# Receiver lines as 16-bit integers, smaller transfers in the edge stage, and straight gather loops

### Which function is being tuned?

```python
# layer 0: scores0 and messages0
att = jnp.einsum('mhd,mhd->mh', Q[receivers], K[senders]) / np.sqrt(DK)
...
msg = att[..., None] * V[senders]
agg = jax.ops.segment_sum(msg, receivers, num_segments=N)
# layer 1: edges1
ip1 = jnp.einsum('eum,eum->eu', p1[edge_dst], p1[edge_src]) / 3.0
s0 = jnp.concatenate([pd0, pd0, ip1], axis=-1)
...
w = ssp(edge_attr @ W_f1) @ W_f2 * (ssp(s0 @ W_s1) @ W_s2)
w1, w2, w3, w4 = jnp.split(w, 4, axis=-1)
x0e, x1e = split_irreps(x[edge_src])
out0 = w1 * x0e * sh0[:, None] + w4 * (jnp.einsum('eum,em->eu', x1e, sh1) / jnp.sqrt(3.0))
out1 = w2[:, :, None] * x0e[:, :, None] * sh1[:, None, :] + w3[:, :, None] * x1e * sh0[:, None, None]
out = jax.ops.segment_sum(merge_irreps(out0, out1), edge_dst, num_segments=N)
# the mixer of layer 1, its first half inside edges1
q_, k_ = jax.nn.relu(q) + scale, jax.nn.relu(k) + scale
kv = jnp.einsum('bnhe,bnhf->bhef', k_, v)
k_sum = jnp.sum(k_, axis=1)
```

### Which lines change?

Receiver lines come as 16-bit integers, in `edges1` for four tiles in four buffers (before: eight tiles in two buffers), and the edge attributes likewise for four tiles in three buffers. The node tile of the mixer is loaded, and its queries are stored, in halves; the node tile has two buffers. The gather and lead indices of all 416 tiles are loaded once. VectorE's mixer step comes after the message of its tile, and the step of tile 15 comes after that of tile 14. The loops of `scores0` and `messages0` are written out for every engine, and an increment of a semaphore that nothing waits for is gone.

```diff
 def scores0 / messages0
-        s_go = s.sem("go")
...
-                        pool.sem_inc(s_go, 1)
                         pool.indirect_dma_start(
...
-                passes(pool, SN, body)
+                written_out(SN, body)
...
 def experts0
-        line, junk = s.sb("line", [P, 2, EH, P], I32), s.sb("junk", [P, 2, P])
+        line, junk = s.sb("line", [P, 2, EH, P], I16), s.sb("junk", [P, 2, P])
...
-                sources = io["src_rows"].rearrange("p t -> (p t)")
+                sources = io["src_lines"]
...
 def edges1
-        xT, q, key = s.sb("xT", [P, D]), s.sb("q", [P, D]), s.sb("key", [P, D])
+        G, GA, DH2 = 4, 3, D // 2
+        xT, q, key = s.sb("xT", [P, 2, D]), s.sb("q", [P, D]), s.sb("key", [P, D])
...
-        ig, il = s.sb("ig", [P, 2, 2, EH], I32), s.sb("il", [P, 2, EH], I32)
-        attr = s.sb("attr", [HID, 2, EH * P])
-        line = s.sb("line", [P, 2, EH, P], I32)
+        ig, il = s.sb("ig", [P, 2, ET], I32), s.sb("il", [P, ET], I32)
+        attr = s.sb("attr", [HID, GA, BW])
+        line = s.sb("line", [P, G, B, P], I16)
...
             @block.sync
-                def body(b):
-                    for h in range(2):
-                        cols = bass.ds((2 * b + h) * EH * P, EH * P)
-                        need(sp, s_prod, EU * (b - 1) + EH * (h + 1))
-                        sp.dma_start(ig[:, h, 0, :], io["src_ix"][b, :, EH * h:EH * (h + 1)]).then_inc(s_ig[h], 16)
-                        sp.dma_start(ig[:, h, 1, :], io["dst_ix"][b, :, EH * h:EH * (h + 1)]).then_inc(s_ig[h], 16)
-                        need(sp, s_h, 4 * (b - 1) + 2 * (h + 1))
-                        sp.dma_start(attr[:, h, :], io["attr"][:, cols]).then_inc(s_attr[h], 16)
-                        need(sp, s_same, 4 * (b - 1) + 2 * (h + 1))
-                        mine = sources[(2 * b + h) * EH * P:(2 * b + h + 1) * EH * P].partition_broadcast(P)
-                        sp.dma_start(line[:, h].rearrange("p t n -> p (t n)"), mine).then_inc(s_line[h], 16)
-                        if h == 1:
-                            node(b)
-                        for r in range(R):
-                            need(sp, s_add[r], 16 * (EU // R * (b - 1) + EH // R * (h + 1)))
-                        sp.dma_start(il[:, h, :], io["lead_ix1"][:, bass.ds(EU * b + EH * h, EH)]).then_inc(s_il[h], 16)
+                def line_in(g):
+                    need(sp, s_same, g - G + 1)
+                    mine = io["src_lines"][BW * g:BW * (g + 1)].partition_broadcast(P)
+                    sp.dma_start(line[:, g % G].rearrange("p t n -> p (t n)"), mine).then_inc(s_line[g % G], 16)
+                def attr_in(g):
+                    need(sp, s_h, g - GA + 1)
+                    sp.dma_start(attr[:, g % GA, :], io["attr"][:, BW * g:BW * (g + 1)]).then_inc(s_attr[g % GA], 16)
+                def node_in(n, h):
+                    need(sp, s_px, PX * (n - 2) + 3)
+                    cols = slice(DH2 * h, DH2 * (h + 1))
+                    sp.dma_start(xT[:, n % 2, cols], io["xhT"][n][:, cols]).then_inc(s_x[n % 2], 16)
+                def queries_out(n, h):
+                    sp.wait_ge(s_q, n + 1)
+                    cols = slice(DH2 * h, DH2 * (h + 1))
+                    sp.dma_start(io["qT"][n][:, cols], q[:, cols]).then_inc(s_qo, 16)
+                sp.dma_start(ig[:].rearrange("p k t -> p (k t)"), io["gather_ix"][:, :]).then_inc(s_ig, 16)
+                sp.dma_start(il[:], io["lead_ix1"][:, :]).then_inc(s_il, 16)
+                for g in range(groups + G):
+                    if g < groups:
+                        line_in(g)
+                        attr_in(g)
+                    n, k = g // G - 1, g % G
+                    if 0 <= n < NT and k < 2:
+                        node_in(n, k)
+                    n, k = (g - 6) // G - 1, (g - 6) % G
+                    if 0 <= n < NT and k < 2:
+                        queries_out(n, k)
...
             @block.vector
-                    if n is not None and k == 15:
+                    if n is not None and k == 14:
                         kv_sums(n, 0)
...
                 def body(b):
                     for k in range(EU):
-                        mixer(b, k)
                         if there := at(b, k + PAIR):
                             pair(*there)
                         if k % B == 1 and (there := at(b, k + 3)):
                             equals(*there)
                         message(b, k)
                         if k % B == 2 and (there := at(b, k + 2)):
                             hidden(*there)
+                        mixer(b, k)
...
 def layouts
+        "src_lines": src_to.astype(np.int16),
-        "dst_ix": blocks(dst),
-        "src_ix": blocks(src),
+        "gather_ix": np.concatenate([src.reshape(ET, P).T, dst.reshape(ET, P).T], axis=1),
```

More of the change, by code:

```diff
@@ L7 @@
 I32 = mybir.dt.int32
+I16 = mybir.dt.int16
 BF16 = mybir.dt.bfloat16
@@ L712, in body @@
                         sp.dma_start(line[:, j, :], lines[bass.ds(SQ * b + j, 1), :]).then_inc(s_line[j], 16)
-                passes(sp, SN, body)
+                written_out(SN, body)
             @block.gpsimd
@@ L750, in body @@
                             score(t - 1, (k - 1) % SB)
-                passes(vec, SN, body)
+                written_out(SN, body)
                 score(ST - 1, SB - 1)
@@ L779, in body @@
                             indices(b + 1, 0)
-                passes(act, SN, body)
+                written_out(SN, body)
             @block.tensor
@@ L810, in body @@
                         expand(b, j, node)
-                passes(pe, SN, body)
+                written_out(SN, body)
 def weights0(nc, io, keep):
@@ L1907, in edges1 @@
         s_w, s_pre = s.sem("weights"), s.sem("prepared")
-        s_ig, s_il, s_line, s_attr = ([s.sem(f"{n}{h}") for h in range(2)] for n in ("gather_ix", "lead_ix", "line", "attributes"))
+        s_ig, s_il = s.sem("gather_ix"), s.sem("lead_ix")
+        s_line, s_attr = ([s.sem(f"{n}{g}") for g in range(r)] for n, r in (("line", G), ("attributes", GA)))
+        s_x = [s.sem(f"xT_in{k}") for k in range(2)]
         s_g = [s.sem(f"gathered{k}") for k in range(S)]
@@ L1913, in edges1 @@
             "steps", "same", "messages", "sums", "rows"))
-        s_mixw, s_x, s_half, s_qo = (s.sem(n) for n in ("mixer_weights", "xT_in", "half", "q_out"))
+        s_mixw, s_half, s_qo = (s.sem(n) for n in ("mixer_weights", "half", "q_out"))
         s_px, s_q, s_key, s_val, s_kvs, s_kv = (s.sem(n) for n in (
@@ L1932, in _ @@
             def _(sp):
[L1933 to L1943, removed]
@@ new lines, in _ @@
+                sp.dma_start(ig[:].rearrange("p k t -> p (k t)"), io["gather_ix"][:, :]).then_inc(s_ig, 16)
+                sp.dma_start(il[:], io["lead_ix1"][:, :]).then_inc(s_il, 16)
+                groups = ET // B
+                for g in range(groups + G):
[8 more added lines that the diff above has]
+                        queries_out(n, k)
@@ L1967, in _ @@
+                sp.wait_ge(s_qo, 32 * NT)
             @block.gpsimd
@@ L1970, in gather @@
                     t = EU * b + k
-                    if k % EH == 0:
-                        pool.wait_ge(s_ig[k // EH], 32 * (b + 1))
                     need(pool, s_msg, t - S + 1)
@@ L1977, in gather @@
                             row, None, table,
-                            bass.IndirectOffsetOnAxis(ap=ig[:, k // EH, n, k % EH:k % EH + 1], axis=0),
+                            bass.IndirectOffsetOnAxis(ap=ig[:, n, t:t + 1], axis=0),
                         ).then_inc(s_g[t % S], 16)
@@ L1982, in scatter @@
                     t = EU * b + k
-                    if k % EH == 0:
-                        pool.wait_ge(s_il[k // EH], 16 * (b + 1))
                     pool.wait_ge(s_row, t + 1)
@@ L1988, in scatter @@
                     pool.indirect_dma_start(
-                        io["acc1"][k % NACC], bass.IndirectOffsetOnAxis(ap=il[:, k // EH, k % EH:k % EH + 1], axis=0),
+                        io["acc1"][k % NACC], bass.IndirectOffsetOnAxis(ap=il[:, t:t + 1], axis=0),
                         out[:, k % R, :], None, compute_op=ALU.add,
@@ L1998, in body @@
                             scatter(*there)
+                pool.wait_ge(s_ig, 16)
                 for k in range(GATHER):
                     gather(0, k)
+                pool.wait_ge(s_il, 16)
                 for b in range(EB):
@@ L2034, in equals @@
                     q = 4 * b + k // B
-                    vec.wait_ge(s_line[k // EH], 16 * (b + 1))
+                    vec.wait_ge(s_line[q % G], 16 * (q // G + 1))
                     need(vec, s_seg, B * (q - 1))
-                    vec.tensor_tensor(same[:, k // B % 2], line[:, k // EH, k % EH:k % EH + B, :],
+                    vec.tensor_tensor(same[:, k // B % 2], line[:, q % G],
                                       keep.src[:, bass.ds(B * q, B)].unsqueeze(2).broadcast_to([P, B, P]),
@@ L2075, in mixer @@
```

(16 more changed lines are left out.)

### What did one profiled run look like?

How to read it: one execution, slowest core, us unless ns; L and a number is a source line. 1 busy time by engine, 2 the same in 40 slices (tenths; PEclk the granted TensorE clock), 3 DMA queues, 4 the chain that set the end, 5 groups by cost and what they waited for, 6 DMA issues and landing times. The chain is left out here.

```text
span 5120.6 us, 66154 instructions
## 1 busy us (share of the span) xinstructions
PE 4424.1 (86%) x16401; PEld 2295.4 (45%) x16402; DVE 3774.5 (74%) x9308; ACT 2112.5 (41%) x4527; POOL 3150.8 (62%) x2739
## 2 busy tenths in 40 slices
PE   6889988886999989789668988898888989898897
PEld 3346632232555545456544444444444444444453
DVE  6622279998999987567737777788777778778784
ACT  1112222222333321123546666666666666666210
POOL 0777767775777750033428888888878888778100
PEclk9999989998999999899889999999999999999898
DMA  4232157776666641377778888888888888888524
GB/s 150 81 121 79 46 151 210 210 210 163 199 198 195 193 130 31 143 267 230 240 247 210 197 205 194 209 209 211 208 205 209 199 211 209 205 202 213 123 93 139
DMA packets 373687, 914.42 MB, mean 179 GB/s; under 512 B 87655, under 2 KB 113622, under 8 KB 373161
## 3 DMA queue, kind: packets, MB, share of 16 engines
q0 software_dynamic: 219792, 675.73, 52.0%
q1 hardware_dynamic: 140687, 207.79, 12.2%
q10 hardware_dynamic: 12954, 27.93, 1.5%
HBM read 690.67 MB, written 221.00 MB: 178 GB/s over the span
## 5 line engine op out<-in xcount | busy, mean ns | idle before, releaser
L1988 POOL DMA_INDIRECT mid_acc<-m_out,m_il x416 | 770.7, 1853 | 151.7 <-issue 110.3
L2278 PE MATMUL m_pws<-m_w,m_hid 32*128 32x512 f32 x832 | 502.5, 685 | 198.5 <-DVE m_hid L2031 195.9
L1976 POOL DMA_INDIRECT m_drow<-mid_drow,m_ig x416 | 480.6, 1155 | 253.6 <-issue 118.6
L950 PE MATMUL m_pm<-m_vrow,m_same 128*128 128x512 f32 x880 | 513.1, 669 | 80.6 <-DVE m_vrow L893 79.4
L422 POOL DMA_INDIRECT mid_slots<-sort_rec,f_row x416 | 409.1, 983 | 228.4 <-issue 126.5
L1976 POOL DMA_INDIRECT m_srow<-mid_srow,m_ig x416 | 466.4, 1121 | 126.8 <-issue 120.4
L2286 PE MATMUL m_pm<-m_msg,m_same 128*128 128x512 f32 x832 | 505.4, 691 | 38.6 <-DVE m_msg L2068 17.7
L877 POOL DMA_INDIRECT m_vrow<-mid_att_rows,m_ix x440 | 429.8, 977 | 166.5 <-PE m_pm L951 90.4
L724 POOL DMA_INDIRECT s_krow<-mid_att_rows,s_ix x440 | 416.0, 945 | 146.9 <-issue 124.0
L2279 PE MATMUL m_pwf<-m_w,m_hid 32*128 32x512 f32 x832 | 502.7, 686 | 0.0
L2221 PEld LDWEIGHTS m_pip<-keep_ident,m_drow 128*128 128x128 f32 x2496 | 377.2, 208 | 251.8 <-issue 234.1
(11 more groups left out here) (379 smaller groups left out, 8748.7 us busy)
## 6 DMA issues: line engine op xcount, KB each, us to landing
e_line<-in_src_rows POOLq DMA_DIRECT2D x52, 512.0 KB
m_line<-in_src_rows SPq DMA_DIRECT2D x52, 512.0 KB
mid_att_rows<-f_rows SPq DMA_DIRECT2D x75, 256.0 KB, 2.0
mid_ys<-e_y SPq DMA_DIRECT2D x57, 256.0 KB, 3.4
g_q<-mid_qT SPq DMA_DIRECT2D x50, 256.0 KB
g_a<-mid_acc SPq DMA_DIRECT2D x50, 256.0 KB
keep_w<-in_w SPq DMA_DIRECT2D x16, 512.0 KB, 9.3
s_krow<-mid_att_rows,s_ix POOLq DMA_INDIRECT x440, 3.7
```

Of the source, the lines that this page charges most:

```text
L950: pe.matmul(pm[k % 4][:, 0:D], mine, vrow[:, k % SS, :], start=True, stop=True)
L1976: pool.indirect_dma_start(row, None, table, bass.IndirectOffsetOnAxis(ap=ig[:, k // EH, n, k % EH:k % EH + 1], axis=0),).then_inc(s_g[t % ...
L1988: pool.indirect_dma_start(io["acc1"][k % NACC], bass.IndirectOffsetOnAxis(ap=il[:, k // EH, k % EH:k % EH + 1], axis=0), out[:, k % R, :], ...
L2278: pe.matmul(pws[k % 2][:], hid[0:HID, par, cols], w_2[0:HID, :], start=True, stop=True)
```

### How fast was the old version?

| what | value |
|---|---|
| median of 3 runs | 5129.22 us (5127.93 to 5158.33) |
| the profiled execution | 5122.39 us, span 5120.6 us |
| TensorE, VectorE, ScalarE, GpSimd busy | 86%, 74%, 41%, 62% of the span |
| mean DMA rate | 179 GB/s, 914.42 MB |
| queue of GpSimd's indirect transfers | 52.0% of 16 DMA engines over the span, 675.73 MB |
| queue of SyncE's and other loads | 12.2%, 207.79 MB |
| granted TensorE clock, mean | 0.931 |

### What was predicted before the run?

The prediction took GpSimd's indirect transfers to set the pace in `edges1`, the longest stage. It summed 5129 - 45 (receiver lines) - 15 (loop in `messages0`) = 5069 us, 8 times in 10 between 4985 and 5135 us.

### Did it help?

New time over old: 0.9734, so faster.

The changed kernel took 4998.36 us (4990.54 to 5006.48, 8 runs) against 5131.97 us for the kernel before on the same chips: ratio 0.9734, 95% interval [0.9716, 0.9752]. The profiled execution took 4983.93 us, its span is 4981.2 us, the mean granted clock 0.951.

A forecast was written before the change was run, and what follows sets the result against it.

The forecast's parts named there:

- What bounds the edge stage: In `edges1` GpSimd sets the pace: three indirect transfers per tile, 4.9 us per tile, about 2050 us for 416 tiles.
- Why the transfers are long: In `edges1` the lengths 1.85, 1.16 and 1.12 us were read as back pressure from DMA engines busy 86%.
- The lines: In `edges1` halving the receiver lines' bytes takes 2 points off the 86% DMA share, about 45 us of 2050.
- The indices: In `edges1` the removed index waits are hardly on GpSimd's path: about 0 us.
- The mixer's order: In `edges1` the moved mixer steps are hardly on GpSimd's path: about 0 us.
- The feared wait of TensorE for the key: Strongest way to a slower kernel: TensorE waits for a message once per node tile, 25 waits, 120 us if unhidden.
- The straight loops: Straight code frees almost nothing in `scores0`; in `messages0` dropping the loop but keeping register loads may give back 15 us.

### Why the prediction gave half of the gain

The prediction was 5069 us, 60 us less than before: 45 us from the receiver lines in the edge stage and 15 us from the straight loop in the message stage of layer 0. The kernel took 4998.36 us. That lies in the stated range of 4985 to 5135 us by the width of the range, and not by the mechanism.

**The cause, in one sentence.** The kernel became 134 us faster, of 5132 us (ratio 0.9734), because GpSimd's indirect transfers in the edge stage, which set its pace, became 0.27 us shorter per tile (4.129 to 3.859 us, 112 us over 416 tiles), held up less by VectorE's instructions with two SBUF inputs once the other loads were smaller and apart, and because VectorE's loop in the message stage of layer 0 was written out (30 us).

**What bounds the edge stage: right.** The prediction said that GpSimd's transfers and their gaps fill the stage. The gain of the stage, 112.9 us, is 416 times the drop of the three lengths, 112 us.

**Why the transfers are long: wrong, and this is the step that failed.** The prediction read the lengths as back pressure from DMA engines that were 86% busy, and priced the change by 2 points of their share, 45 us of 2050. After the change the DMA engines are busier (0.91) and the transfers shorter. What lengthens a transfer is VectorE. Of the transfers that began while VectorE was idle or in a step that reads PSUM, none of 492 was long (over 0.3 us above the usual length) in the kernel before; one step, the hidden layer's, with inputs in PSUM and SBUF, is an exception, with 8 of 52 long and 7 us in all. Of those that began under an instruction with two SBUF inputs, 235 of 704 were long, and the excess was 228 us in all; after the change it was 119 us. With a PSUM input given to four of those instructions of the changed kernel, VectorE's instructions as many and as long, the transfers lost a further 52 us, and none of the 217 that began under the four was long. The Trainium skill states this in the page "SBUF — State Buffer", section "Who interferes with whom": a VectorE instruction with two SBUF inputs contends with a GpSimd instruction that reads SBUF. The traces agree with that: each transfer here takes its indices from an SBUF tile, and a gather of 0.99 us took 3.86 us at the worst.

**The lines: the right part, mis-sized.** 16-bit lines by four tiles alone, in the kernel before, made the edge stage 31.5 us shorter (45 predicted). With 32-bit lines put back into the changed kernel it took 74.7 us more. A load acts through what leaves with it at once: it delays the gathers, VectorE waits for rows and then runs without a pause, and GpSimd's next transfers stand against that. Behind one bunch in the trace before, VectorE is busy 2.43 of 6 us, then 6.00 of 6 us, and GpSimd passes three transfers instead of five. Within 15 us of a line's load VectorE waits over 2 us behind all 25 of the larger bunches and 14 of the 24 smaller ones (the first and last 60 us of the stage left out). The excess in the 10 us after such waits was 112 us before, 28 us after the change and 107 us with the 32-bit lines back. That the two costs of the lines differ because of what left together with them is argued and not shown. A mean share of DMA time shows none of this.

**The indices: priced at 0, worth 43 us.** The prediction took the index waits to be hardly on GpSimd's path, and GpSimd does wait for an index tile only once, at the start (99.8 us before, 101.4 us after). But the small lead-index load stood in SyncE's queue behind a wait for scatters, and so held all other loads back until they went out together, some 640 KB and 1.1 MB per pass. Indices loaded once, added to the lines, took 43.4 us more off the edge stage. The reverse agrees: with the same bytes in the same pieces, but bunched behind that wait, the changed kernel's edge stage took 61.5 us more. The costs of bytes and of bunching (74.7 and 61.5 us) sum to more than the 112.9 us gained, so they are not two separate gains. The last 38.0 us, from lines and indices (2086.2 us) to all parts (2048.2 us), belong to what is left: node tiles in halves with two buffers, query halves, attributes by four tiles, and the mixer's order. They were not run one by one, except for the last.

**The mixer's order: rightly about 0.** With VectorE's mixer steps put back ahead of the message the edge stage took 2043.6 us, against 2048.2 us. The feared wait of TensorE for the key, up to 120 us, is 10.1 us in all; another of 33.1 us came with it, ahead of the mixer's next products, and neither made the stage longer.

**The straight loops: the right stage, half the size.** In the first gather stage nothing moved (571.2 to 570.1 us), as said. In the message stage 15 us were forecast and 29.8 us came; with VectorE's loop alone put back the stage took 602.7 us. The forecast left about 1.2 us of the 2 us per pass to register loads; what stayed is 0.9 us (19.3 us over 22 passes). That gives 22.6 us. VectorE's waits for TensorE's product in the same stage give most of the other 7 us: between 1275 and 1810 us they were 6.8 us before, 0.6 us after and 9.2 us with the loop back. TensorE's granted clock between 1280 and 1800 us was 0.96, 1.00 and 0.95 in these three; whether the clock makes these waits is not shown.

### What carries over to other kernels?

When GpSimd issues gathers and scatters and sets the pace, look at the spread of its instructions' lengths before putting them down to busy DMA engines: compare the long ones with what VectorE ran at that moment. Pauses of VectorE, and here all but one of its steps with an input in PSUM, cost GpSimd nothing; two SBUF inputs did. Second, a queue that carries a small load behind a late wait bunches all loads behind it: load small tables once, and cut what remains into pieces that leave one at a time.

### What did the runs show of the hardware?

- A gather of 0.99 us took up to 3.86 us, and a scatter of 1.63 us up to 3.33 us, in the kernel before, when they began under VectorE instructions with two SBUF inputs. The 3.86 us one was held through eleven of them in a row, until one that reads PSUM; no transfer was held beyond the first such instruction or pause, and 91 of 243 long ones were let go sooner. Under four VectorE instructions like these but with one input in PSUM transfers kept their length (217 of 217).
- Busier DMA engines went with shorter issue: 0.91 and 3.859 us after, 0.86 and 4.129 us before.
- A loop that is written out saved VectorE about 1.4 us per pass of 20 tiles (29.8 us over 22 passes, waits for TensorE included), and nothing in `scores0`, where VectorE was busy 62.88 and 62.28 of 64 us before and after.
